# Scores of q and k as two float32r parts, two heads side by side on halves of the array's rows

**Trace summary.** The page is one execution under the profiler, slowest core; times in us unless marked ns, Lnnn a source line. Parts: engine busy times, 40 slices in busy tenths (PEclk is TensorE's granted clock), DMA queues, the critical chain, the costliest instruction groups (busy, mean ns, idle before and its releaser), DMA issues. The chain is left out here.

```text
span 499.1 us, 10164 instructions
## 1 busy us (share of the span) xinstructions
PE 425.9 (85%) x3350; PEld 223.4 (45%) x3350; DVE 354.9 (71%) x772; ACT 340.2 (68%) x406; POOL 246.3 (49%) x252
## 2 busy tenths in 40 slices
PE   2989598879797916799999939999999999999994
PEld 1566545344352503455565523444443434444442
DVE  5674875578797943978888845778777777677775
ACT  2465543767686723488887828887878887888780
POOL 6477000677777788800000037716547465665671
PEclk9989798988897965899999968999999999999998
DMA  6868467432488792225342001372747474756001
GB/s 189 307 217 263 113 201 246 122 96 77 73 164 146 148 154 51 70 77 148 114 113 78 16 22 37 78 165 46 170 107 153 100 153 95 147 111 128 24 2 42
DMA packets 45615, 59.41 MB, mean 119 GB/s; under 512 B 9530, under 2 KB 37644, under 8 KB 44412
## 3 DMA queue, kind: packets, MB, share of 16 engines
q1 hardware_dynamic: 40332, 56.08, 46.1%
q0 software_dynamic: 4096, 2.62, 2.6%
q10 hardware_dynamic: 1152, 0.26, 0.3%
HBM read 44.00 MB, written 20.71 MB: 130 GB/s over the span
## 5 line engine op out<-in xcount | busy, mean ns | idle before, releaser
L1425 ACT ACTIVATE pb<-ps 128x1024 f32<-128x1024 f32 x160 | 155.4, 1024 | 30.3 <-PE ps L1547 30.3
L1460 DVE TENSOR_TENSOR pb<-pb,keep_min 128x512 f32<-128x512 f32 (+1 forms) x160 | 105.3, 669 | 58.9 <-ACT pb L1425 58.4
L1091 ACT ACTIVATE cp<-pm 128x1024 bf16<-128x1024 f32 x112 | 110.9, 1022 | 45.1 <-PE pm L1153 39.6
L1547 PE MATMUL ps<-qT,kT 74*128 74x384 bf16 (+3 forms) x512 | 96.0, 308 | 3.7 <-ACTq L1415 2.1
L924 POOL DMA_INDIRECT xg_d<-xn_all,idx x64 | 65.8, 1028 | 60.4 <-issue 60.4
L958 DVE TENSOR_REDUCE blkmax<-pm 128x8 f32<-128x1024 f32 x48 | 58.7, 1222 | 44.9 <-PE pm L1153 44.6
L1565 PE MATMUL po<-pb,v_s 128*32 128x512 f32 (+3 forms) x1024 | 89.3, 445 | 0.7 <-DVE pb L1460 0.7
L1391 POOL DMA_INDIRECT g<-y_d,idx_s x64 | 70.5, 1102 | 23.9 <-issue 17.1
L1547 PEld LDWEIGHTS ps<-qT,kT 74*128 74x128 bf16 x512 | 37.8, 98 | 76.7 <-ACT pb L1425 47.5
L1144 PE MATMUL pm<-mk,mq 32*128 32x128 bf16 (+3 forms) x512 | 43.5, 315 | 19.3 <-DMA mk<-kp_d 9.1
L1153 PE MATMUL pm<-hide,ident_bf 128*128 128x256 bf16 (+1 forms) x320 | 48.5, 265 | 0.0
(11 more groups left out here) (142 smaller groups left out, 570.3 us busy)
## 6 DMA issues: line engine op xcount, KB each, us to landing
qT<-qp_d SPq DMA_DIRECT2D x24, 384.0 KB
kT<-kp_d SPq DMA_DIRECT2D x24, 384.0 KB
mq<-qp_d SPq DMA_DIRECT2D x64, 64.0 KB, 3.1
mk<-kp_d SPq DMA_DIRECT2D x64, 64.0 KB, 3.2
w_s<-in_L_ffn_W_dram SPq DMA_DIRECT2D x16, 256.0 KB, 3.2
qp_d<-parts SPq DMA_DIRECT2D x8, 384.0 KB, 2.8
kp_d<-parts SPq DMA_DIRECT2D x8, 384.0 KB, 3.4
xT<-xnT_d SPq DMA_DIRECT2D x12, 256.0 KB, 4.7
```

What stands on the lines that cost most here:

```text
L1091: act.activation(cp[:, y % NCP, :, :], pm[:, bank:bank + 2, :].rearrange("p a (b c) -> p (a b) c", c=P), ACT.Copy).then_inc(b_cp, 1)
L1425: act.activation(pb[:, r, :], ps[:, s:s + 2, :].rearrange("p a c -> p (a c)"), ACT.Exp).then_inc(a_e, 1)
L1460: dve.tensor_tensor(v, v, m, ALU.min).then_inc(a_m, 1)
L1547: mm = pe.matmul(o, kT[0:SROWS, k % 2, h, kt * P:(kt + 1) * P], qT[0:SROWS, k % 2, h, 0:nq], start=(c0 % 512 == 0), stop=True, skip_group_ ...
```

**Timings so far.**

| | before |
|---|---|
| median of 3 runs | 507.67 us (501.86 to 508.01) |
| profiled execution: own time | 500.97 us |
| profiled execution: span | 499.1 us, mean granted TensorE clock 0.928 |
| PE busy | 425.9 us (85%) |
| DVE busy | 354.9 us (71%) |
| ACT busy | 340.2 us (68%) |
| POOL busy | 246.3 us (49%) |
| DMA | 59.41 MB, mean 119 GB/s |

**Task.**

```python
xn = layernorm(x)                                   # x: (8, 512, 128) float32
q = (xn @ Wq.T + bq).reshape(B, T, 16, 8)           # k, v alike
scores = einsum('bqhd,bkhd->bhqk', q, k) * attn_scale[0]
scores = where(mask, -inf, scores)                  # mask of 64-token chunks
out = einsum('bhqk,bkhd->bqhd', softmax(scores), v).reshape(B, T, 128)
x + (out @ Wo.T + bo) + moe(xn)                     # moe: router, 8 experts of 128x512x128,
                                                    # a dense fallback for tokens over capacity
```

**Modification.** q and k are kept as two float32 tiles rounded to float32r instead of three bf16 parts: four products, 32 rows, and two shift rows make 34 rows a head. `qT` and `kT` become float32, with heads 0 to 7 on rows 0 to 33 and heads 8 to 15 on rows 64 to 97; the pieces of a unit go alternately to the two halves. The operands of the second block's products become float32r too and lie in slot 1 of `qT` and `kT` (`mq`, `mk`), so the third block's slot 1 is loaded only after the second block's last product. The first block has no third part, and its orders on DVE, ACT and PE are others. Wo's rows are loaded in another order, to fit the new order of heads.

```diff
-NPARTS = 3
+NPARTS = 2
+SIDES = 2
+SIDE = P // SIDES
+HS = H // SIDES
-MLOADS = 16
+MLOADS = 12
...
-        qT = sb("qT", [P, 2, H, T], BF16)
-        kT = sb("kT", [P, 2, H, T], BF16)
+        qT = sb("qT", [P, 2, HS, T])
+        kT = sb("kT", [P, 2, HS, T])
+        mq = qT[:, 1, :, :].rearrange("p (n g) t -> p n g t", g=G)
+        mk = kT[:, 1, :, :].rearrange("p (n g) t -> p n g t", g=G)
...
+        def load_rows(sp, q_rows, k_rows, nb, heads, sem):
+
+            def some(d, first, n):
+                rows = d[bass.ds(nb * NPARTS * P + first * H, n * H), :].rearrange("(r h) t -> r h t", h=H)
+                return rows[:, heads, :].rearrange("r h t -> r (h t)")
+
+            sp.dma_start(q_rows(0, QROWS), some(qp_d, 0, PROWS).unsqueeze(0)
+                         .to_broadcast([NPARTS, PROWS, (heads.stop - heads.start) * T])).then_inc(sem, 16)
+            for a in range(NPARTS):
+                sp.dma_start(k_rows(a * PROWS, PROWS), some(kp_d, a * D, D).unsqueeze(0)
+                             .to_broadcast([NPARTS, D, (heads.stop - heads.start) * T])).then_inc(sem, 16)
...
-                def rest_of(n, m):
+                def second_part(n, m):
...
-                    if n:
-                        dve.wait_ge(s_p3, 2 * (n - 1) + m + 1)
-                    dve.scalar_tensor_tensor(out=rem[:, m, :], in0=pq[:, pa_bank(n, m), :], scalar=bT[:, col:col + 1],
-                                             in1=parts[:, n % 2, m, 0, :], op0=ALU.add, op1=ALU.subtract).then_inc(s_r1, 1)
-
-                def last_part(n, m):
-                    dve.wait_ge(s_p2, 2 * n + m + 1)
-                    dve.tensor_tensor(parts[:, n % 2, m, 2, :], rem[:, m, :], parts[:, n % 2, m, 1, :],
-                                      ALU.subtract).then_inc(s_p3, 1)
+                    dve.scalar_tensor_tensor(out=parts[:, n % 2, m, 1, :].bitcast(F32R), in0=pq[:, pa_bank(n, m), :],
+                                             scalar=bT[:, col:col + 1], in1=parts[:, n % 2, m, 0, :],
+                                             op0=ALU.add, op1=ALU.subtract).then_inc(s_p2, 1)
...
-                def second_parts(n):
-                    for m in range(2):
-                        act.wait_ge(s_r1, 2 * n + m + 1)
-                        act.activation(parts[:, n % 2, m, 1, :], rem[:, m, :], ACT.Copy).then_inc(s_p2, 1)
...
-                for k in range(2):
-                    load_qk(sp, k, k, a_ld[k])
+                load_qk(sp, 0, 0, a_ld[0])
...
+                sp.wait_ge(b_st[1], 16)
+                sp.wait_ge(b_s, B * NS)
+                load_qk(sp, 1, 1, a_ld[1])
+                load_shifts(sp, 1, 1)
...
-                        pe.matmul(pm[:, bank + b, at * P:(at + m) * P], mq[rows, n % 2, hg, qt * P:(qt + 1) * P],
-                                  mk[rows, n % 2, hg, kt * P:(kt + m) * P],
+                        pe.matmul(pm[:, bank + b, at * P:(at + m) * P], mq[rows, n % 2, hg, qt * P:(qt + 1) * P].bitcast(F32R),
+                                  mk[rows, n % 2, hg, kt * P:(kt + m) * P].bitcast(F32R),
...
         def pieces(u):
             if u < 2:
-                return [(2 * u + a, 3, a * 512, 512) for a in range(2)]
+                return [(u + 2 * side, 3, side * 512, 512) for side in range(SIDES)]
             if u < 4:
-                return [x for a in range(2) for x in ((2 * (u - 2) + a, 2, a * 512, 384),
-                                                       (2 * (u - 2) + a, 0, a * 512 + 384, 128))]
-            return [(a, 1, a * 256, 256) for a in range(4)]
+                return [(u - 2 + 2 * side, kt, side * 512 + c0, nq) for kt, c0, nq in ((2, 0, 384), (0, 384, 128))
+                        for side in range(SIDES)]
+            return [(a + 2 * side, 1, side * 512 + a * 256, 256) for a in range(2) for side in range(SIDES)]
...
                     for a, kt, c0, nq in pieces(u):
-                        h = 2 * G * (g // 2) + 2 * a + g % 2
+                        rows, h = slice(SIDE * (a // 2), SIDE * (a // 2) + SROWS), head(g // 2, a, g % 2) % HS
                         o = ps[:, s + c0 // 512, c0 % 512:c0 % 512 + nq]
-                        mm = pe.matmul(o, kT[0:SROWS, k % 2, h, kt * P:(kt + 1) * P], qT[0:SROWS, k % 2, h, 0:nq],
+                        mm = pe.matmul(o, kT[rows, k % 2, h, kt * P:(kt + 1) * P].bitcast(F32R),
+                                       qT[rows, k % 2, h, 0:nq].bitcast(F32R),
```

More of the change, by code:

```diff
@@ L1 @@
-import struct
 from contextlib import ExitStack
@@ L12 @@
 I32 = mybir.dt.int32
+F32R = mybir.dt.float32r
 P = 128
@@ L28 @@
 ST = [(0, P), (P, P), (2 * P, CAP - 2 * P)]
-NPARTS = 3
+NPARTS = 2
 PROWS = NPARTS * D
 QROWS = NPARTS * PROWS
-QBLOCKS = 2 * NPARTS
-MLOADS = 16
+SIDES = 2
+SIDE = P // SIDES
+HS = H // SIDES
+MLOADS = 12
+LOADS = 9
 EPS = 1e-5
@@ L40 @@
 RING = 10
-BF16_ONES = struct.unpack("<f", bytes([0x80, 0x3F, 0x80, 0x3F]))[0]
 class Count:
@@ L60, in moe_attention_kernel @@
                          Wr, W1, b1, W2, b2, fw1, fb1, fw2, fb2, out):
-    qp_d = nc.dram_tensor("qp_d", (B * QBLOCKS * P, T), BF16, kind="Internal").ap()
-    kp_d = nc.dram_tensor("kp_d", (B * NPARTS * P, T), BF16, kind="Internal").ap()
+    qp_d = nc.dram_tensor("qp_d", (B * NPARTS * P, T), F32, kind="Internal").ap()
+    kp_d = nc.dram_tensor("kp_d", (B * NPARTS * P, T), F32, kind="Internal").ap()
     xnT_d = nc.dram_tensor("xnT_d", (P, TOK), F32, kind="Internal").ap()
     xg_d = nc.dram_tensor("xg_d", (SLOTS, P), F32, kind="Internal").ap()
-    sh_d = nc.dram_tensor("sh_d", (B + 2, P, P), BF16, kind="Internal").ap()
+    sh_d = nc.dram_tensor("sh_d", (B, P, P), F32, kind="Internal").ap()
     y_d = nc.dram_tensor("y_d", (SLOTS, P), F32, kind="Internal").ap()
@@ L104, in moe_attention_kernel @@
         wgt = sb("wgt", [P, TOPK + 1, NT])
-        qT = sb("qT", [P, 2, H, T], BF16)
-        kT = sb("kT", [P, 2, H, T], BF16)
+        qT = sb("qT", [P, 2, HS, T])
+        kT = sb("kT", [P, 2, HS, T])
+        mq = qT[:, 1, :, :].rearrange("p (n g) t -> p n g t", g=G)
+        mk = kT[:, 1, :, :].rearrange("p (n g) t -> p n g t", g=G)
         xT2 = sb("xT2", [P, 2, T])
         c12 = ctx.enter_context(ExitStack())
-        mq = sb("mq", [P, 2, G, T], BF16, c=c12)
-        mk = sb("mk", [P, 2, G, T], BF16, c=c12)
         xn_all = sb("xn_all", [P, NT, P], c=c12)
@@ L148, in moe_attention_kernel @@
         mhalf = sb("mhalf", [P, NT], c=c1)
[L149 to L152, removed]
+        parts = sb("parts", [P, 2, 2, NPARTS, T], c=c1)
+        wn = parts[:, 1, 1, 0, :].rearrange("p (w c) -> p w c", w=4)
+        brows_dh = parts[0:NBR, 1, 1, 1, 0:P]
         pt = banks("pt", 1, c1)
@@ L160, in moe_attention_kernel @@
         p_rank = pl[:, 0, 512 - NT:512]
-        zeros = qT[:, 0, :, :].rearrange("p h t -> p (h t)").bitcast(F32)[:, 0:SLOTS // 2]
+        zeros = qT[:, 0, :, :].rearrange("p h t -> p (h t)")[:, 0:SLOTS // 2]
         s_x = [sem(f"x_loaded{i}") for i in range(5)]
@@ L189, in moe_attention_kernel @@
         s_p1 = sem("part1_ready")
-        s_r1 = sem("rem_ready")
         s_p2 = sem("part2_ready")
-        s_p3 = sem("part3_ready")
         s_xst = sem("xnT_stored")
@@ L224, in bc8 @@
             return a.unsqueeze(2).to_broadcast([P, NT, E])
-        def load_qk(sp, nb, slot, sem):
[L228 to L234, removed]
+        def load_rows(sp, q_rows, k_rows, nb, heads, sem):
[7 more added lines that the diff above has]
+                             .to_broadcast([NPARTS, D, (heads.stop - heads.start) * T])).then_inc(sem, 16)
@@ L236, in load_m, with rows_of @@
+        def load_qk(sp, nb, slot, sem):
+            for side in range(SIDES):
+                def rows_of(tile):
+                    return lambda r, n: tile[SIDE * side + r:SIDE * side + r + n, slot, :, :].rearrange("r h t -> r (h t)")
+                load_rows(sp, rows_of(qT), rows_of(kT), nb, slice(HS * side, HS * (side + 1)), sem)
         def load_m(sp, n):
             for hq in range(G):
[L239 to L248, removed]
@@ L250, in load_shifts, with rows_of @@
+                def rows_of(tile):
+                    return lambda r, some: tile[QROWS * hq + r:QROWS * hq + r + some, n % 2, :, :].rearrange("r g t -> r (g t)")
+                load_rows(sp, rows_of(mq), rows_of(mk), n, slice(G * hq, G * (hq + 1)), b_ld[n % 2])
         def load_shifts(sp, n, k):
-            sp.dma_start(qT[QROWS:SROWS, k, :, :],
-                         sh_d.rearrange("b (a r) t -> (b a) (r t)", a=2)[bass.ds(2 * n, 2), :]
-                         .rearrange("a (h t) -> a h t", h=H)).then_inc(a_ld[k], 16)
+            for side in range(SIDES):
+                sp.dma_start(qT[SIDE * side + QROWS:SIDE * side + SROWS, k, :, :].rearrange("a h t -> a (h t)"),
+                             sh_d.rearrange("b (a s r) t -> (b a) s (r t)", a=2, s=SIDES)[bass.ds(2 * n, 2), side, :]).then_inc(a_ld[k], 16)
@@ L275, in _ @@
                 load_x(0, TPB, s_x[0])
```

(132 more changed lines are left out.)

**Predicted.** PE was taken to limit the third stage (177.44 of 180 us busy); 20 us gained there and 4 us in stages one and two took 507.7 to about 484 us, 8 times in 10 between 465 and 503.

**Effect.** The edit cost 71.4% of the run time.

| | before | after |
|---|---|---|
| median | 507.84 us (501.86 to 509.85, 4 runs) | 867.14 us (863.81 to 870.15, 4 runs) |
| profiled execution: span | 499.1 us | 862.1 us |
| mean granted TensorE clock | 0.928 | 0.736 |
| first block ends (first product of the second) | 88.8 us | 143.4 us |
| second block ends (first score product of the third) | 294.8 us | 526.0 us |

The ratio is 1.714, with a 95% interval of 1.697 to 1.732. Every block became longer: the first by 55 us, the second by 177 us (206 to 383), the third by 132 us.

The account below looks back on a forecast made before the run.

Parts of the forecast that it names:

- the one on the loads: Stage two: one early q/k load traded for twice the bytes per operand load; with stage one, 4 us gained.
- The way to the slower side that I named: Third stage: float32r columns cost what float32 columns do, a unit about 1.0 us, total about 575 us; given little chance.
- Products on two halves run side by side: Third stage, PE: a unit's two heads lie on different halves of the array's rows, so their products overlap.
- A unit falls from 0.53 to 0.33 us, 32 us of PE work and 20 us of time: Third stage: 160 score units save 0.2 us each on PE if float32r columns cost like bf16; 20 of 32 us show.
- Four us gained in blocks one and two: Stages one and two: fewer ACT and DVE operations per projection, one early load traded for doubled bytes; 4 us gained together.

**Why the prediction was wrong.**

I forecast 484 us, 24 us less than before; it became 867 us, 359 more.

**The step that failed** is the one on the loads. The prediction took the new loads by their bytes alone ("twice the bytes in each load of its products' operands"), counted a small gain for the first two blocks together, and put the loads of the third block at nothing without a reason. It never looked at how a transfer is cut. The new loads read q and k with `to_broadcast([2, rows, ...])`, which puts a count of 2 outermost, and they then ran on about two of the 16 DMA engines: in a steady stretch of the third block exactly two DMA packets were in flight in 89% of the time and never fewer, and the busy share was 0.17 at 64 GB/s, where it had been 0.49 at 102. With the two counts exchanged, the same number of transfers of the same bytes gave 515.7 us. With an outermost 2 that repeats nothing, the time was 867.1 us again, with two packets in flight in 90% of the stretch. So the main cause of the outcome is shown: **the outermost count of 2 in the loads of q and k, which costs about 351 of the 359 us.** The Trainium skill says it outright in "DMA: Bandwidth & Descriptors", under "Rules for kernel authors": a leading zero-stride broadcast of c copies confines the whole DMA to at most c engines. The trace agrees, with its two packets in flight. The same page of the Trainium skill, in "Why a DMA increments its semaphore by 16 and not by 1", takes as the number of engines the largest one up to 16 that divides the sizes of both access patterns' slowest dimensions, sizes of 1 left out. The run at 867.1 us without a repeat agrees: a size of 2 did it without a stride of zero.

A load of a batch, 2 MB of q and k, takes about 40 us at 50 to 55 GB/s (an estimate from its bytes and the measured rate), more than the 23.7 us in which PE had worked through a batch. So PE waits about 14 us and more at a time, 95 us over the third block and 17 more for shift rows; in the second block it waits 140 us for its operands and 43 us for the experts' rows, which SP issues behind them; in the first ACT waits 83 us for stores of parts, the most of it for stores behind the loads in the same queue. The clock falls with the waits: behind one of 13.7 us the granted clock was 0.50 for the next 3.6 us and two products took 0.80 us, not 0.50, and the mean over a steady stretch of the third block was 0.74, not 1.00.

**The way to the slower side that I named** (float32r columns as dear as float32 columns, 575 us; 507.7 and 75 make 583) did not happen. A second product of 512 float32r columns on the same half cost at most 0.23 us, close to the 0.2 us that I had taken for a bf16 product.

**Products on two halves run side by side:** right. A unit took 0.43 us with its heads on two halves, 0.66 with both on one.

**A unit falls from 0.53 to 0.33 us, 32 us of PE work and 20 us of time:** the mechanism was right, the size was not. It fell to 0.43. The 0.33 was read off bf16 products on four row groups, whose four weights loaded in 0.11 to 0.13 us; the float32r kernel shows 0.22 to 0.30 us for four such weights, and the same four products, float32r, take 0.44. The units of small pieces had taken 0.44 to 0.54 (the 1.04 us that I read for two of them is the length of their row; to the next start it is 0.97), so a group of five units fell from 2.49 to 2.17 us, 1.3 us a batch and 10 us over eight. The transposes and the last projection behind float32r units gave back about 0.5 us a batch (four transposes: 0.44 before, 0.59 after). With the loads mended, PE was busy in the third block for 190.1 us, not 194.9, and idle for 1.7 us more, so the block took 201.3 us, not 204.3.
**Four us gained in blocks one and two:** wrong in sign even with the loads mended. The first block then ended at 92.3 us (88.8 before): ACT waited 29.8 us for stores of parts (3.8 in the first 100 us before), 19.9 of them for two stores that SP issues behind the second block's doubled loads. The second block took 218.3 us, 12.3 more than before. The prediction counted the loads of its products and left out the products, which became float32r too: PE was busy with them for 55.8 us, not 43.4, and with all its work there for 175.1, not 164.0. Its idle time hardly changed (43.2 us, 42.0 before), since it waited longer for the experts' rows (18.5 us, 5.7 before) and shorter for operands (1.9, 9.1 before). That the dearer products lengthen the second block is read from these numbers and was not tried by itself. So with the loads mended the first block loses 3.5 us, the second 12.3, and the third gains 3.0, in the profiled runs; by the medians that kernel is 1.7% slower than the one before, not faster.

**What to carry to other kernels.**

When a load is written as a broadcast or with a rearranged source, look at which count stands outermost on either side, before counting bytes: put the rows outermost and the copies inside, and choose the order of the contraction rows so that this is possible. A low DMA share with a flat GB/s and waits for DMA on the chain was here the mark of transfers on few engines, not of a full memory. And a change of operand type is priced in every block that uses the operands, with its weight loads and with what follows behind them in the same engine, not by its columns alone.

**What the runs showed of the hardware that was not expected.**

- All these loads together ran at a flat 50 to 55 GB/s, with an outermost count of 2, whether the count had a step of zero or not. Two DMA packets were in flight in 89 and 90% of the time in the third block. The kernel before, whose loads have 24 rows outermost, most often had twelve in flight.
- Plain transfers of 16 and 8 rows kept the DMA engines at 0.66 busy for 95 GB/s in the third block (567.6 us in all), while transfers of the same bytes with two copies inside needed 0.52 for 115 GB/s (515.7 us). A packet of 16 KB took 1.89 us there and 1.21 us here (medians), beside 0.61 us when two were in flight. What makes the difference stays open.
- With both heads of a unit on one half of the rows, the granted clock stayed at 0.50 (1.2 GHz) from 310 to 440 us, although the profile shows PE busy without a gap from 330 us on; with the heads on two halves it was back at 1.00 by 330 us. A busy PE in the profile was no promise of the full clock here, and why it stayed low is open.
